# Two reorderings in a four-layer graph kernel: the first layer's front, and the passage from second to third layer

## What was changed

First layer's front: ScalarE copies the turned features and the transformed features in separate steps, makes the first two high halves right after the first chunk, and scales the first chunk's features ahead of the copy of the fourth; VectorE makes the first two low halves one step of column sums earlier; TensorE does the degrees of the first chunk ahead of turning the fourth, and the attention vectors after the fourth product with the degrees of the second chunk. The order of the loads, and of the row blocks (odd and even ones now have a semaphore each), is new. Passage: the four low halves of GpSimd go to VectorE, the last tile's high and low halves come earlier in the lists, sums of dots later, and the fourth broadcast of left terms after the seventh half of adj instead of after the eighth; a fifth half is loaded ahead of the layer's weights. Blank lines and some context are left out.

```diff
--- before.py
+++ after.py
@@ -234,13 +234,13 @@
...
         turned_after = (28, 30, 31)
-        rows_summed_after = {4: 8, 6: 9, 7: 10, 8: 11, 14: 12, 15: 13, 16: 14, 17: 15}
+        rows_summed_after = {7: 9, 8: 11, 9: 8, 11: 10, 14: 13, 15: 12, 16: 15, 17: 14}
         x_loaded = [sem(f"x_loaded{q}") for q in range(NU)]
...
         nat_loaded = [sem(f"nat_loaded{i}") for i in range(2)]
-        nat_summed = sem("nat_summed")
+        nat_summed = [sem(f"nat_summed{i}") for i in range(2)]
         deg_summed = sem("deg_summed")
@@ -276,13 +276,13 @@
             def load_natural(t):
-                if t % 2:
+                if t == 9:
                     sp.wait_ge(done0, 2)
-                else:
+                elif t == 8:
                     sp.wait_ge(xw_out, 2 * NC)
                     sp.wait_ge(wlr_out, 1)
-                if t >= 10:
-                    sp.wait_ge(nat_summed, t - 9)
+                else:
+                    sp.wait_ge(nat_summed[t % 2], (t - 8) // 2)
                 sp.dma_start(natural_slot(t).rearrange("p r n -> p (r n)"), adj_rows[t, :, :])\
@@ -300,23 +300,25 @@
...
                 load_unit(1, q)
+            load_unit(2, 0)
+            load_unit(2, 1)
+            load_natural(9)
+            sp.dma_start(bias0[:, :], T["b0"].partition_broadcast(P)).then_inc(w0_loaded, 16)
+            load_natural(11)
             load_natural(8)
-            load_all(sp, [(bias0[:, :], T["b0"].partition_broadcast(P)),
-                          (GW[:, 2, :], T["Wa"][0, D:2 * D].partition_broadcast(P)),
+            load_all(sp, [(GW[:, 2, :], T["Wa"][0, D:2 * D].partition_broadcast(P)),
                           (GW[:, 3, :], T["Wb"][0, D:2 * D].partition_broadcast(P))], w0_loaded)
-            load_unit(2, 0)
-            load_natural(9)
-            load_unit(2, 1)
-            load_natural(10)
-            load_natural(11)
             load_unit(2, 2)
             load_unit(2, 3)
+            load_natural(10)
             load_unit(3, 0)
+            load_natural(13)
             load_unit(3, 1)
             load_unit(3, 2)
-            for t in range(12, NT):
-                load_natural(t)
-            sp.wait_ge(nat_summed, 7)
+            load_natural(12)
+            load_natural(15)
+            load_natural(14)
+            sp.wait_ge(nat_summed[0], 4)
             load_unit(3, NU - 1)
@@ -353,13 +355,16 @@
...
         def _(act):
-            def transform(c):
+            def copy_turned(c):
                 for k in range(DK):
...
                     act.activation(XT0[:, k, :], PS[:, transpose_bank(c, k), :], ACT.Copy).then_inc(xt_copied, 1)
+            def copy_features(c):
                 for p in range(2):
@@ -385,15 +390,18 @@
...
                 row = natural_slot(t).rearrange("p r n -> p (r n)")
-                act.activation(row, row, ACT.Copy, accum_out=deg[:, t:t + 1]).then_inc(nat_summed, 1)
-            transform(0)
-            transform(1)
-            transform(2)
+                act.activation(row, row, ACT.Copy, accum_out=deg[:, t:t + 1]).then_inc(nat_summed[t % 2], 1)
+            copy_turned(0)
+            copy_features(0)
             high(0)
             high(1)
-            transform(3)
+            for c in (1, 2):
+                copy_turned(c)
+                copy_features(c)
+            copy_turned(3)
             scale_features(0)
+            copy_features(3)
             high(2)
@@ -438,7 +446,7 @@
...
                 if c:
-                    pe.wait_ge(gw_made, 1)
+                    pe.wait_ge(deg_read, c)
                 for j in range(TC):
@@ -448,7 +456,7 @@
...
                 pe.wait_ge(avec_made, 2 * DK)
-                pe.wait_ge(deg_read, 1)
+                pe.wait_ge(deg_read, 2)
                 for h in range(2):
@@ -462,7 +470,7 @@
...
                     if c == NC - 1:
-                        pe.wait_ge(deg_read, 2)
+                        pe.wait_ge(gw_made, 1)
                     for b in range(2):
@@ -486,16 +494,16 @@
...
             transform(2)
+            degrees(0)
             turn_x(3)
-            degrees(0)
             transform(3)
-            attention_vectors()
             pe.wait_ge(zeros_made, 1)
...
                 product(n)
-                if n == 2:
+                if n == 3:
                     degrees(1)
+                    attention_vectors()
                 if n in turned_after:
@@ -530,7 +538,8 @@
...
                 t = slice(TC * c, TC * c + TC)
-                v.wait_ge(nat_summed, TC * (c - 1))
+                for i in range(2):
+                    v.wait_ge(nat_summed[i], 2 * (c - 1))
                 v.tensor_scalar(dis[:, t], deg[:, t], EPS_DEG, None, ALU.add).then_inc(deg_read, 1)
@@ -566,24 +575,22 @@
...
             add_degrees(0, 1)
-            add_degrees(0, 2)
             low(0)
             low(1)
+            add_degrees(0, 2)
             add_degrees(0, 3)
             sum_degrees(0)
-            degree_columns(0)
             v.wait_ge(gw_loaded, 32)
...
                                 ALU.mult).then_inc(avec_made, 1)
+            degree_columns(0)
+            add_degrees(1, 0)
             split_features(0)
-            add_degrees(1, 0)
             low(2)
...
             add_degrees(1, 2)
-            v.wait_ge(wlr_out, 1)
-            v.tensor_copy(GW[:, 0:2, :], PS[:, 7, :].rearrange("p (a d) -> p a d", a=2)).then_inc(gw_made, 1)
             add_degrees(1, 3)
@@ -598,6 +605,9 @@
...
                 low(n)
+                if n == PAIRS0 + 3:
+                    v.wait_ge(wlr_out, 1)
+                    v.tensor_copy(GW[:, 0:2, :], PS[:, 7, :].rearrange("p (a d) -> p a d", a=2)).then_inc(gw_made, 1)
                 for c in range(NC - 1):
@@ -742,7 +752,8 @@
...
             sp.wait_ge(done0, last_pair[0] + 1)
-            sp.wait_ge(nat_summed, NT - 8)
+            for i in range(2):
+                sp.wait_ge(nat_summed[i], 4)
             def load(t, s):
@@ -910,11 +921,15 @@
...
             sum_dots(act, NT - 4)
+            high(NT - 1, 0)
+            high(NT - 1, 1)
+            copy_left(act, 0)
+            leak(act, 0, 0)
+            high(NT - 1, 2)
+            exponent_half(act, 0, 0)
+            high(NT - 1, 3)
             high_half(act, 0, 0)
             high_half(act, 0, 1)
-            copy_left(act, 0)
-            for g in range(NU):
-                high(NT - 1, g)
         @parts.gpsimd
@@ -946,12 +961,8 @@
...
             inverse_root(NT - 2, 0)
-            low_half(pool, 0, 0, raw_half(0))
+            inverse_root(NT - 1, 1)
             multiply(NT - 2)
-            low_half(pool, 0, 1, raw_half(1))
-            inverse_root(NT - 1, 1)
-            low_half(pool, 0, 2, raw_half(2))
-            low_half(pool, 0, 3, raw_half(3))
             multiply(NT - 1)
@@ -1042,6 +1053,8 @@
...
                     mask_bias(t + 1, 1 - s, (t + 1) // 2)
+                else:
+                    left_diagonals(v, 0)
                 low(t - 1, 1 - s, 3)
@@ -1082,18 +1095,23 @@
...
                 tile(t)
-            left_diagonals(v, 0)
             tile(NT - 1)
+            low(NT - 1, 1, 0)
+            low(NT - 1, 1, 1)
             take_rows(NT - 2, 0)
-            for g in range(NU):
-                low(NT - 1, 1, g)
+            low(NT - 1, 1, 2)
+            left_diagonals(v, 1)
+            low(NT - 1, 1, 3)
+            masked_half(v, 0, 0)
+            low_half(v, 0, 0, raw_half(0))
+            left_diagonals(v, 2)
             normalise_tile(NT - 2, 0)
-            left_diagonals(v, 1)
-            left_diagonals(v, 2)
-            masked_half(v, 0, 0)
             split_low(v, 0, high2, features2)
+            low_half(v, 0, 1, raw_half(1))
             take_rows(NT - 1, 1)
             split_low(v, 1, high2, features2)
+            low_half(v, 0, 2, raw_half(2))
+            low_half(v, 0, 3, raw_half(3))
             normalise_tile(NT - 1, 1)
@@ -1183,13 +1201,13 @@
...
                 sp.dma_start(raw_half(h), adj_halves[h, :, :, c * CW:c * CW + CW]).then_inc(half_loaded[h % HS], 16)
-            for h in range(HS):
+            for h in range(HS + 1):
                 load(0, h)
...
             load_all(sp, plan, w2_loaded)
-            for h in range(HS, NH):
+            for h in range(HS + 1, NH):
                 load(0, h)
@@ -1246,6 +1264,8 @@
...
             act.wait_ge(normed, TC * q + TC)
+            if normed is normed1:
+                act.wait_ge(summed, NT)
             t = slice(UJ * q, UJ * q + UJ)
@@ -1318,31 +1338,27 @@
...
                 act.activation(RA[:, :, :], RA[:, :, :], ACT.Tanh, scale=0.5).then_inc(mix_tanh, 1)
-            leak(act, 0, 0)
-            sum_dots(act, NT - 3)
-            exponent_half(act, 0, 0)
-            act.wait_ge(summed, NT)
             split_high(act, 0, normed1, high2)
-            leak(act, 0, 1)
             split_high(act, 1, normed1, high2)
             high(0, 2)
+            leak(act, 0, 1)
+            high(0, 3)
```

(41 more changed lines are left out.)

## What the kernel has to compute

```python
# x: (2048, 256), adj: (2048, 2048), float32
# layer 0
deg = adj.sum(axis=1)
dis = (deg + 1e-8) ** (-0.5)
h = (dis[:, None] * adj * dis[None, :]) @ x
x = layernorm(x + h @ W.T + b)
# layer 1
node_att = softmax(x @ node_w, axis=0)
h = x @ edge_w
e = where(adj > 0, h @ h.T, NEG_BIG)
x = layernorm(x + adj * (node_att * softmax(e, axis=1)) @ (x @ weight) + bias)
# layer 2
attn_a = sigmoid(concat([adj @ x, x], 1) @ Wa.T + ba)   # attn_b with Wb, bb
h = x @ W_sa
scores = (h @ a_sa[0, :256])[:, None] + (h @ a_sa[0, 256:])[None, :]
e = where(adj != 0, exp(-leaky_relu(scores, 0.01)), 0.0)
x_a = (e / (e.sum(axis=1, keepdims=True) + 1e-5)) @ h
x_b = adj @ (x @ W_gcnb) + b_gcnb
x = layernorm(x + sigmoid(attn_a * x_a + attn_b * x_b))
# layer 3
x = layernorm(x + adj @ (x @ W.T + b))
```

## The kernel as it stood

| what | value |
|---|---|
| time, median of 3 runs (lowest, highest) | 717.99 us (717.81, 718.23) |
| profiled execution: time, span | 714.98 us, 713.0 us |
| TensorE matmul busy | 654.9 us, 92% |
| VectorE busy | 576.8 us, 81% |
| ScalarE busy | 381.8 us, 54% |
| GpSimd busy | 152.7 us, 21% |
| DMA moved | 83.10 MB, mean 117 GB/s |

### One profiled run, no edit

How to read it: one execution, slowest core, us unless ns; L and a number is a source line. 1 busy time by engine, 2 the same in 40 slices (tenths; PEclk the granted TensorE clock), 3 DMA queues, 4 the chain that set the end, 5 groups by cost and what they waited for, 6 DMA issues and landing times.

```text
span 713.0 us, 10393 instructions
## 1 busy us (share of the span) xinstructions
PE 654.9 (92%) x3936; PEld 576.9 (81%) x3936; DVE 576.8 (81%) x1030; ACT 381.8 (54%) x603; POOL 152.7 (21%) x148
## 2 busy tenths in 40 slices
PE   6689999999799999999887969999999999799994
PEld 5579999989799999999765758887887877588883
DVE  2475569879788899999979789799899889876673
ACT  2346563244447465665697498668668424233420
POOL 0002251124023333434384000000000025300000
PEclk9898999999999999999999999999999999999998
DMA  8866834000121313223232213213212262345500
GB/s 315 303 218 267 330 154 163 1 1 1 64 114 60 119 60 119 85 94 119 80 99 88 97 60 115 62 59 97 83 58 89 62 208 108 124 171 181 174 29 29
DMA packets 37632, 83.10 MB, mean 117 GB/s; under 512 B 3152, under 2 KB 9936, under 8 KB 34512
## 3 DMA queue, kind: packets, MB, share of 16 engines
q1 hardware_dynamic: 37584, 82.46, 33.6%
HBM read 80.35 MB, written 2.10 MB: 116 GB/s over the span
## 4 chain that ended last, share of the span: by engine, by line
PE 60%; DVE 28%; issue 6%; ACT 3%; POOL 2%; DMA 1%; POOLq 0%; DVEq 0%; SPq 0%; ACTq 0%
PE PS L160 12%; PE PS L476 11%; PE PS L810 8%; PE PS L1514 8%; PE PS L174 6%; PE PS L781 6%; PE PS L798 3%; PE PS L432 3%; DVE EL L1564 2%; DVE EM L1556 2%; DVE Zacc L1628 2%; DVE ring L974 2%; DVE ring L994 2%; DVE WL L985 2%; DVE TT L516 1%
## 5 line engine op out<-in xcount | busy, mean ns | idle before, releaser
L201 POOL TENSOR_TENSOR rstd<-rstd,mhalf 128x4 f32<-128x4 f32 x12 | 15.8, 1320 | 326.0 <-DVE rstd L196 326.0
L1225 DVE TENSOR_TENSOR ML<-ring,MH 128x1024 fp32r<-128x1024 f32 x54 | 65.8, 1221 | 18.1 <-ACT MH L1309 17.4
L876 ACT ACTIVATE WH<-PS 128x512 fp32r<-128x512 f32 x64 | 37.8, 593 | 73.8 <-PE PS L798 73.8
L810 PE MATMUL PS<-UH,WH 128*128 128x256 f32 x256 | 75.8, 296 | 0.8 <-DVE WL L985 0.8
L476 PE MATMUL PS<-UH,MH 128*128 128x256 f32 x256 | 73.9, 289 | 1.0 <-DVE UL L540 1.0
L476 PE MATMUL PS<-UL,MH 128*128 128x256 f32 x256 | 73.5, 287 | 0.0
L476 PE MATMUL PS<-UH,AL 128*128 128x256 f32 x256 | 73.4, 287 | 0.0
L810 PE MATMUL PS<-UH,WL 128*128 128x256 f32 x256 | 72.9, 285 | 0.0
L810 PE MATMUL PS<-UL,WH 128*128 128x256 f32 x256 | 72.8, 284 | 0.0
L1309 ACT ACTIVATE MH<-ring 128x1024 fp32r<-128x1024 f32 x32 | 33.8, 1059 | 54.3 <-PE PS L1514 45.5
L942 POOL TENSOR_TENSOR row_dots<-X,GW 128x256 f32<-128x256 f32 x64 | 50.6, 822 | 47.5 <-DVE X L1019 45.3
(11 more groups left out here) (192 smaller groups left out, 1934.8 us busy)
## 6 DMA issues: line engine op xcount, KB each, us to landing
ring<-adjT SPq DMA_DIRECT2D x20, 1024.0 KB, 5.2
ring<-adj SPq DMA_DIRECT2D x20, 1024.0 KB, 4.8
ring<-adjT SPq DMA_DIRECT2D x32, 512.0 KB, 3.7
A<-adjT SPq DMA_DIRECT2D x12, 1024.0 KB, 10.4
A<-adj SPq DMA_DIRECT2D x4, 1024.0 KB, 8.7
X<-x SPq DMA_DIRECT2D x4, 512.0 KB, 10.4
out<-X SPq DMA_DIRECT2D x4, 512.0 KB, 5.1
bias<-b SPq DMA_DIRECT2D x3, 128.0 KB, 4.6
```

Of the source, the lines that this page charges most:

```text
L810: last = pe.matmul(PS[:, 6 + t % 2, 0:D], w[:, jt, :], u[:, jt, :], start=(jt == 0 and n == 0), stop=(jt == NT - 1 and n == 2))
L876: act.activation(WH[:, UJ * g:UJ * g + UJ, :].rearrange("p t i -> p (t i)"), PS[:, 4 + g % 2, :], ACT.Copy).then_inc(turned_high, 1)
L1225: eng.tensor_tensor(ML2[:, h % HS, :, :], raw, MH2[:, h % HS, :, :].bitcast(F32), ALU.subtract).then_inc(half_low, 1)
```

## Measured

Run time went down by 1.7%.

The new kernel takes 705.25 us (median of 4 runs, 703.89 to 707.62) against 718.0 us (717.81 to 718.23) before: ratio 0.9829, 95% interval 0.9802 to 0.9856. The profiled execution took 703.89 us and its span fell from 713.0 to 702.1 us, 10.9 us less. Single executions of one kernel on one chip differ by up to 5 us (714.83 to 719.81 us for the kernel before), so a span read from one execution is a weaker measure than a ratio.

The account below looks back on a forecast made before the run. TensorE was taken as the bound, busy 92% of the span, so only its idle time in the front and the passage could be gained: 717.99 - 5 - 9 = 704 us, range 698 to 711.

Parts of the forecast that it names:

- 5 us from the front: First layer's front: products from the nineteenth pair on gain 5 us, not 8, and these 5 us stay.
- 9 us from the passage: Passage from second to third layer: of TensorE's 13.2 us of waits for low halves, 9 us gained and 4 left.
- the three causes given for it: Passage: low halves late through GpSimd's row products, ScalarE behind their sums, and a late fourth broadcast; all removed, no separate sizes.
- 13.2 us of TensorE's waits for low halves: Passage: TensorE's waits before the change, 5.8 + 4.8 + 1.8 + 0.8 us.
- 4 were to stay: Passage: VectorE, needing four operations per half, ends last in the chunk's final products, so 4 of 13.2 us remain.
- GpSimd's share: Passage: GpSimd computes four low halves between its row products, making them late; VectorE takes the four subtractions over.
- the first product: Front: the first adjacency product starts about 6 us sooner.
- the second chunk's features: Front: the second chunk's scaled features, at 57.6 us before, come about 8 us sooner.
- filling the queue's idle time with two other loads: Front: two other loads in the queue's idle time hasten the last row block by some 5 us.
- the loads wait for sums: Front: the loads of eight 1 MB row blocks, summed in turn, still wait for ScalarE's sums, so not all gain lasts.

## Review

### Why the prediction was right, and where a size was off

The forecast was 704 us (698 to 711), 5 us from the front and 9 us from the passage; the kernel took 705.25 us. Both reorderings run alone gave 2.6 us (front) and 9.7 us (passage). The main cause of the measured gain is the passage: with it alone reordered the kernel takes 0.9865 of the time before, and with the whole change 0.9829.

The passage, forecast at 9 us, came out right in size, and each of the three causes given for it shows a loss, though the sum behind the size was partly luck. It was said that low halves came late because GpSimd computed four of them, because ScalarE stood behind sums of row products that GpSimd had not finished, and because the fourth chunk's broadcast of left terms came late. Each was undone by itself in the new kernel. With ScalarE's sums put back ahead of its fifth high half, that half starts at 383.18 instead of 370.72 us and 9.2 us are lost, the largest loss of the three; but VectorE then stands 10.6 us for that half, because its new list wants it early, so this is not the share that the old place had in the time before. With GpSimd's subtractions put back 5.5 us are lost by the ratios (3.0 us in the span). With the broadcast put back 2.4 us are lost by the ratios, whose intervals overlap (4.4 us in the span), although ScalarE then stands still for 8.33 us: TensorE's waits for low halves of the exponents grow only by 1.0 us. The losses add to more than the whole passage gives, so none is a share of it. The forecast listed the three side by side without sizes.

The 9 us were reasoned from 13.2 us of TensorE's waits for low halves, of which 4 were to stay. In fact 7.7 us stayed, 5.2 of them for the low halves of the exponents (5.8 before), so that 5.5 us went. The rest of the gain came from what was not counted: waits in the second layer's last tile fell from 2.9 to 1.1 us, and the lower clock behind the 4.8 us wait (a granted clock of 0.59 from 388 to 392 us, twelve matmuls where nineteen fit) disappeared, an estimated 1.5 us. The sum was right by luck in so far as two omissions, some 3.3 us, made up for the 3.7 us of waits that were taken to vanish and stayed.

The reason why GpSimd's share mattered was not quite the one given. It was said that its halves came late behind row products; with them put back ahead of the products, TensorE no longer waited for GpSimd's halves and time was still lost, most of it because VectorE's instructions lengthen beside them: four small ones on 128x128 took 5.12 us instead of 0.86, and TensorE waited 2.6 us for them. A normalisation of 0.41 us took 2.49 us beside a half on GpSimd. The Trainium skill says in "SBUF — State Buffer", section "Who interferes with whom", that VectorE in a two-port mode, which such scalings can enter, contends with GpSimd for a shared pair of ports, and that whichever issues first keeps the pair for its whole instruction while the other is blocked. The trace agrees in time: the normalisation starts 0.06 us behind a GpSimd half and takes about as long as one (2.4 us). No trace shows the mode.

The front was mis-sized: 5 us forecast, 2.6 us measured with the front alone reordered (1.3 to 4.0), and 1.7 us left in the trace of the new kernel, where the same high half of adj starts at 106.65 instead of 108.30 us. Its first steps came as forecast: the first product 7.3 us sooner (6 forecast), the second chunk's features 8.4 us sooner (8 forecast). The step that failed was that filling the queue's idle time with two other loads would hasten the last row block by 5 us. The last block is issued at 88.94 us (89.26 before), because the second one is issued only at 54.69 us: it waits for the sum of the first, which stands in ScalarE's list behind a scaling that itself waits 8.33 us. TensorE idles 6.7 us for the third chunk's features, and runs at the lower clock level for some 5 us after. Its waits in the front were 13.0 us before and are 13.1 us after: they moved and did not shrink, and where the 2.6 us come from is not shown. With that one sum moved ahead of the scaling the 6.7 us fall to 1.6 us, and the time to 0.973 of before instead of 0.983, about 7 us less. The forecast saw that the loads wait for sums, and did not follow where the first sum stands in its list.

### What to carry to other kernels

When a list is reordered, follow each wait to the instruction that stands ahead of its releaser on the same engine: a sum of 1.9 us that stood behind an unrelated wait held up the seven loads behind it and cost 7 us, and another pair of sums, put back ahead of a half that VectorE's list wants early, cost 9 us in the passage. A long standstill of an engine (10.44 us of ScalarE for one copy) was worth about 2 to 4 us, so ask what TensorE has to do meanwhile. Add up TensorE's waits before and after: a first product 7.3 us sooner was followed by waits as long in total as before. Moving work off GpSimd can pay even where VectorE is the busier engine, if VectorE's instructions beside it are long in the trace and short elsewhere.

### What the runs showed of the hardware

Some of VectorE's fp32 instructions stretch beside GpSimd, by very different amounts. Beside two GpSimd subtractions on 128x1024, four scalings of 128x128 took 5.12 us (0.86 us alone); a masking on 128x1024, begun beside such a subtraction, took 3.44 us (1.22). Beside GpSimd's products on 128x256, subtractions and additions on 128x1024 took up to 1.77 us (1.22). GpSimd stretches as well: the four products of a tile took 2.81 us while VectorE stood still (with ScalarE's sums put back) and 6.53 us beside VectorE's work on 128x1024 in SBUF, mostly subtractions. What VectorE does counts, not how busy it is: beside a VectorE that worked without a break, mostly with an input in PSUM, the same four took 2.82 us (at 340.99 us of the new kernel).

A wait of TensorE can cost more than its length. After idle stretches of 6.7 us (first layer) and 4.8 us (passage) the granted clock was at the lower of its two levels, 1.2 GHz, and that cost, by estimate, another 2.2 and 1.5 us. The Trainium skill says in "TensorE: Matmul & The Clock Gate", section "What's actually happening", that the gate has these two levels and falls to the lower one when TensorE is idle; the rows of 0.50 and 1.00 agree.
